# Small attentions: GpSimd subtracts the maximum, the exponential follows the transposes

## The diff under test

VectorE's part stays: it writes negated scores and the negated maximum. GpSimd now computes `neg_max - probs` in place for every tile, TensorE transposes this shifted score, and ScalarE's exponential reads the transposed tile in PSUM and writes `pt`; the copies by VectorE and ScalarE are gone. In layers 1 and 2 a step handles two tiles, with one exponential of 128x1024 for both (E = 2); in layer 3 one tile of 128x768 (E = 1). PSUM is dealt out anew: two score banks in layers 1 and 2 instead of four, one score buffer (of two banks) in layer 3 instead of two; two pairs of banks for transposed tiles. Tiles ahead: 4 in layers 1 and 2, 3 in layer 3. The places of chunks and mixes in the round are listed anew, by steps.

```diff
-        self.NSB = 4 // self.parts
-        self.ahead, self.max_ahead, self.exp_ahead = self.NSB, self.NSB, max(1, self.NSB - 1)
-        self.NPB = 8 // self.parts
+        self.NSB = 2 // self.parts
+        self.E = 2 // self.parts
+        self.NS = self.GT // self.E
+        self.ahead = 4 if self.parts == 1 else 3
+        self.NPB = 8 if self.parts == 1 else 4
...
+        for j in range(2 * self.UQ):
+            step = 2 * j + 4 if self.E == 2 else 4 * j + 6
+            now = step < self.NS
+            (self.before_turns if now else self.late_before)[step % self.NS] = ("av", j)
+            (self.after_turns if now else self.late_after)[step % self.NS] = ("back", j)
...
-L1 = Small("l1", 32, 8, 8, 512, 8.0 ** -0.5, 5, 6, 3)
-L2 = Small("l2", 16, 16, 16, 512, 0.25, 5, 7, 2)
-L3 = Small("l3", 16, 16, 16, 768, 1.0 / 16, 4, 9, 3)
+L1 = Small("l1", 32, 8, 8, 512, 8.0 ** -0.5, 2, 4, 2)
+L2 = Small("l2", 16, 16, 16, 512, 0.25, 2, 5, 1)
+L3 = Small("l3", 16, 16, 16, 768, 1.0 / 16, 2, 9, 3)
...
         if L.parts == 1:
-            s_bank = lambda g: sh.one(g % 4)[:, 0:PW].rearrange("p (c k) -> p c k", c=1)
+            s_bank = lambda g: sh.one(g % 2)[:, 0:PW].rearrange("p (c k) -> p c k", c=1)
         else:
-            s_bank = lambda g: sh.bank[g % 2][:, :, 0:PW]
+            s_bank = lambda g: sh.bank[0][:, :, 0:PW]
+        t_pair = lambda e: sh.bank[1 + e % 2][:, :, 0:PW]
...
+            with pool.Fori(0, B) as b:
+                for g in range(GT):
+                    pool.wait_ge(max_ready, TILE.after(b, g))
+                    pool.nop().then_inc(waits_taken_pool, 1)
+                    pool.tensor_tensor(probs[:, g % L.NPB, :], neg_max[:, g % L.NPB:g % L.NPB + 1].broadcast_to([P, SK]),
+                                       probs[:, g % L.NPB, :], ALU.subtract).then_inc(shifted, 1)
...
             def turn(it, g):
-                pe.wait_ge(exp_ready, TILE.after(it, g))
...
+                pe.wait_ge(shifted, SHIFT.after(it, g))
+                if g % E == 0:
+                    pe.wait_ge(pt_ready, EXPS.after(it, g // E - 2))
+                for s in range(KT):
+                    half, at = (g % 2, s) if L.parts == 1 else (s // TP, s % TP)
+                    last = pe.transpose(t_pair(g // E)[:, half, at * P:(at + 1) * P],
+                                        probs[:, g % L.NPB, s * P:(s + 1) * P], sh.ident[:])
+                last.then_inc(turned, 1)
...
             def round_of(it, first=False, last=False):
+                for e in range(L.NS):
+                    for g in range(e * E + L.ahead, (e + 1) * E + L.ahead):
+                        if g < GT:
+                            scores(it, g)
+                        elif not last:
+                            scores(it + 1, g - GT)
+                    if e in L.late_before and not first:
+                        mix(it - 1, L.late_before[e])
+                    if e in L.before_turns:
+                        mix(it, L.before_turns[e])
+                    for x in L.chunk_at.get(e, []):
                         if x in L.v_chunks or not last:
                             chunk(it, x)
+                    for g in range(e * E, (e + 1) * E):
+                        turn(it, g)
+                    if e in L.late_after and not first:
+                        mix(it - 1, L.late_after[e])
+                    if e in L.after_turns:
+                        mix(it, L.after_turns[e])
...
-            def exp(it, g):
-                act.wait_ge(max_ready, TILE.after(it, g))
-                to = probs[:, g % L.NPB, :].rearrange("p (c k) -> p c k", c=L.parts)
-                at = neg_max[:, g % L.NPB:g % L.NPB + 1]
-                act.activation(to, to, ACT.Exp, bias=at,
-                               scale=-1.0).then_inc(exp_ready, 1)
...
+            def exp(it, e):
+                j, h = e * E // 4, e * E % 4
+                act.wait_ge(turned, TURN.after(it, (e + 1) * E - 1))
+                act.wait_ge(mix_done, pt_free(it, j))
+                to = pt[:, j % 2, h:h + E, :, :].rearrange("p h s q -> p (h s) q")
+                act.activation(to.rearrange("p (c s) q -> p c s q", c=2), t_pair(e).rearrange("p c (s q) -> p c s q", s=TP),
+                               ACT.Exp).then_inc(pt_ready, 1)
```

More of the change, by code:

```diff
@@ L787, with __init__ @@
 class Small:
-    def __init__(self, name, heads, hd, kv_heads, keys, scale, mix_from, early_from, early_step):
+    def __init__(self, name, heads, hd, kv_heads, keys, scale, values_at, early_from, early_step):
         self.name, self.NH, self.HD, self.KVH, self.SK, self.scale = name, heads, hd, kv_heads, keys, scale
@@ L812, in __init__ @@
         for i, x in enumerate(self.v_chunks):
-            self.chunk_at.setdefault((3 if self.KT == 4 else 1) + i, []).append(x)
+            self.chunk_at.setdefault(values_at + i, []).append(x)
         for i, x in enumerate(self.early):
@@ L818, in __init__ @@
         self.n_mix = {x: n for n, x in enumerate(self.mixes)}
[L820 to L826, removed]
+        self.before_turns, self.after_turns, self.late_before, self.late_after = {}, {}, {}, {}
+        for j in range(2 * self.UQ):
[3 more added lines that the diff above has]
+            (self.after_turns if now else self.late_after)[step % self.NS] = ("back", j)
+        self.n_late = 2 * len(self.late_before) + 2
+        self.late_before[5 - self.E] = ("turn", 0)
+        self.late_after[5 if self.E == 1 else 3] = ("out", 0)
         self.CHUNK = Steps(len(self.v_chunks) + len(self.early), len(self.early))
@@ L846, in small_attention @@
 def small_attention(nc, sh, L, k_src, weights, cols_dram, rows_dram, mask_dram, gate_dram, dest):
-    HD, UQ, GT, KH, SK, KT, PW = L.HD, L.UQ, L.GT, L.KH, L.SK, L.KT, L.PW
+    HD, UQ, GT, KH, SK, KT, PW, E = L.HD, L.UQ, L.GT, L.KH, L.SK, L.KT, L.PW, L.E
     key_mask = L is not L1
@@ L853, in small_attention @@
     TILE = Steps(GT, 4)
-    TURN = Steps(GT * L.parts, L.NPB * L.parts)
-    PARTS = Steps(GT * L.parts // 2, 1)
+    SHIFT = Steps(GT)
+    TURN = Steps(GT, L.NPB)
+    EXPS = Steps(L.NS, 2)
     MIX = Steps(len(L.mixes), len(L.mixes))
@@ L895, in small_attention @@
                  "w_high w_split cols_ready gate_ready chunk_done chunk_high chunk_used q_full_ready q_high "
-                 "scores_ready max_ready exp_ready turned pt_copied_dve pt_copied_act mix_done mix_used "
-                 "attn_high inv_ready result_ready stack_loaded0 stack_loaded1 waits_taken_dve waits_taken_sp")
+                 "scores_ready max_ready shifted turned pt_ready mix_done mix_used "
+                 "attn_high inv_ready result_ready stack_loaded0 stack_loaded1 waits_taken_dve waits_taken_sp waits_taken_pool")
         (queries_stored, keys_stored0, keys_stored1, weights_loaded, small_loaded, x_loaded, src_loaded, mask_loaded, mask_copied, mask_row_steps, setup_done,
          w_high, w_split, cols_ready, gate_ready, chunk_done, chunk_high, chunk_used, q_full_ready, q_high,
-         scores_ready, max_ready, exp_ready, turned, pt_copied_dve, pt_copied_act, mix_done, mix_used,
-         attn_high, inv_ready, result_ready, stack_loaded0, stack_loaded1, waits_taken_dve, waits_taken_sp) = map(sem, names.split())
+         scores_ready, max_ready, shifted, turned, pt_ready, mix_done, mix_used,
+         attn_high, inv_ready, result_ready, stack_loaded0, stack_loaded1, waits_taken_dve, waits_taken_sp, waits_taken_pool) = map(sem, names.split())
         stack_loaded = (stack_loaded0, stack_loaded1)
         keys_stored = (keys_stored0, keys_stored1)
-        pt_copied = (pt_copied_dve, pt_copied_act)
         NSM = 2 + (L is L2)
@@ L908, in small_attention @@
         if L.parts == 1:
-            s_bank = lambda g: sh.one(g % 4)[:, 0:PW].rearrange("p (c k) -> p c k", c=1)
+            s_bank = lambda g: sh.one(g % 2)[:, 0:PW].rearrange("p (c k) -> p c k", c=1)
         else:
-            s_bank = lambda g: sh.bank[g % 2][:, :, 0:PW]
+            s_bank = lambda g: sh.bank[0][:, :, 0:PW]
+        t_pair = lambda e: sh.bank[1 + e % 2][:, :, 0:PW]
+        TP = PW // P
         m_bank = sh.one(7)
         bank_of = lambda x, start: sh.one(L.early.index(x)) if start else sh.one(6)
[L915 to L919, removed]
+        pt_free = lambda it, j: MIX.after(it, L.n_mix["av", j - 2]) if j >= 2 else \
+            MIX.after(it - 1, L.n_mix["av", j - 2 + halves])
         stack_count = lambda it, qd: (it * (UQ // 2) + qd // 2 + 1) * 16 * L.stack_dmas
@@ L1101, in mix @@
                 if kind == "av":
-                    for e in range(2):
-                        pe.wait_ge(pt_copied[e], PARTS.after(it, part_of(4 * j + 3, L.parts - 1) // 2))
+                    pe.wait_ge(pt_ready, EXPS.after(it, (4 * j + 3) // E))
                     pe.wait_ge(chunk_used, L.chunk_count(it, L.v_chunks[-1]))
@@ L1126, in round_of @@
             def round_of(it, first=False, last=False):
[L1127 to L1132, removed]
+                for e in range(L.NS):
```

(38 more changed lines are left out.)

## What the kernel has to compute

```python
# layer 1: 32 heads of 8, 8 key heads, 512 keys; layer 2: 16 heads of 16, 512 keys;
# layer 3: 16 heads of 16, 768 keys (512 context tokens + 256 of the stream)
scores = einsum(q, k) * scale + mask
attn = softmax(scores, axis=-1)
out = einsum(attn, v)
out = out.reshape(b, l, H) @ Wo + bo    # then residual; norms and MLPs are in other functions
```

## Baseline

| what | us |
|---|---|
| median of 3 runs (2221.72 to 2231.37) | 2224.85 |
| span of the profiled execution | 2221.8 |
| TensorE busy (matmul) in it | 1953.6 (88%) |
| VectorE busy | 1581.0 (71%) |
| ScalarE busy | 1289.0 (58%) |
| GpSimd busy | 548.1 (25%) |
| stretch with layer 1's small attention | 335 (1243 to 1578) |
| stretch with layer 2's | 185 (1646 to 1831) |
| stretch with layer 3's | 292 (1868 to 2160) |

### Profiler output for the unedited kernel

One profiled execution on the slowest core, in us unless ns is written; L12 is line 12 of the kernel. 1 busy time (PEld: TensorE's weight loads), 2 busy tenths in 40 slices (PEclk: granted clock), 3 DMA queues, 4 the chain that ended last, 5 costly groups with the idle time before them and its releaser, 6 DMA issues. The chain is left out here.

```text
span 2221.8 us, 52851 instructions
## 1 busy us (share of the span) xinstructions
PE 1953.6 (88%) x16584; PEld 1682.1 (76%) x16584; DVE 1581.0 (71%) x4169; ACT 1289.0 (58%) x2688; POOL 548.1 (25%) x979
## 2 busy tenths in 40 slices
PE   4999999999689999999979699999449985888868
PEld 3888898988578989888867577777337774777757
DVE  5766766767566767766765598798748884787765
ACT  2655555655255555655543488688337773766652
POOL 2444444444134444444431000000120002000001
PEclk7999999999799999999989799999769997999999
DMA  5000000000000000000010311110145415434320
GB/s 190 24 18 19 19 14 19 19 5 20 17 6 21 15 19 19 9 16 19 20 41 1 107 32 55 56 33 17 43 124 125 125 34 148 86 94 88 72 56 19
DMA packets 60090, 103.87 MB, mean 47 GB/s; under 512 B 8770, under 2 KB 32776, under 8 KB 59156
## 3 DMA queue, kind: packets, MB, share of 16 engines
q1 hardware_dynamic: 58916, 101.04, 16.4%
q10 hardware_dynamic: 1008, 0.70, 0.1%
HBM read 66.82 MB, written 18.87 MB: 39 GB/s over the span
## 5 line engine op out<-in xcount | busy, mean ns | idle before, releaser
L356 POOL TENSOR_TENSOR probs<-probs,denom 128x512 f32<-128x512 f32 x256 | 266.4, 1040 | 503.9 <-DVE denom L694 501.6
L683 DVE CUSTOM_DVE_ANT_0 junk<-bank,zeros,lk_pair 128x512 f32<-128x512 f32 x256 | 189.8, 746 | 43.6 <-PE bank L41 40.6
L1187 ACT ACTIVATE l1probs<-l1probs,l1neg_max 128x512 f32<-128x512 f32 x256 | 183.7, 722 | 50.5 <-DVE l1neg_max L1289 48.8
L571 ACT ACTIVATE probs<-bank,neg_max 128x512 f32<-128x512 f32 x256 | 176.0, 687 | 61.1 <-DVE neg_max L683 61.0
L1289 DVE CUSTOM_DVE_ANT_0 l1probs<-bank,l1mask 128x512 f32<-128x512 f32 x256 | 175.0, 686 | 33.4 <-PE bank L1083 27.4
L700 DVE TENSOR_TENSOR pt_lo<-bank,pt_hi 128x512 fp32r<-128x512 f32 x256 | 172.4, 674 | 6.5 <-ACT pt_hi L584 6.5
L584 ACT ACTIVATE pt_hi<-bank 128x512 fp32r<-128x512 f32 x256 | 152.4, 595 | 35.9 <-PE bank L466 35.9
L1094 PE MATMUL bank<-ident,l1probs 128*128 128x128 f32 x1024 | 161.1, 280 | 9.2 <-ACT l1probs L1187 6.1
L1289 DVE CUSTOM_DVE_ANT_1 l3probs<-bank,l3zeros 128x768 f32<-128x768 f32 x128 | 122.2, 955 | 60.0 <-PE bank L1083 57.5
L39 PE MATMUL bank<-pt_hi,v_hi 128*128 128x256 f32 x512 | 153.9, 300 | 7.9 <-DVE xs L670 5.7
L1094 PEld LDWEIGHTS bank<-ident,l1probs 128*128 128x128 f32 x1024 | 122.1, 143 | 41.5 <-issue 15.7
(11 more groups left out here) (378 smaller groups left out, 6045.3 us busy)
## 6 DMA issues: line engine op xcount, KB each, us to landing
raw<-in_packs_dram SPq DMA_DIRECT2D x17, 768.0 KB, 4.1
l3k_stack<-l_k_rows SPq DMA_DIRECT2D x48, 192.0 KB
l2k_stack<-l_k_rows SPq DMA_DIRECT2D x48, 128.0 KB
raw<-in_packs_dram SPq DMA_DIRECT2D x17, 277.0 KB, 2.7
wq_all<-in_wq_dram SPq DMA_DIRECT2D x2, 2048.0 KB, 8.0
l1q_stack<-l_q_rows SPq DMA_DIRECT2D x96, 32.0 KB
l2q_stack<-l_q_rows SPq DMA_DIRECT2D x48, 64.0 KB
l3q_stack<-l_q_rows SPq DMA_DIRECT2D x48, 64.0 KB
```

What stands on the lines that cost most here:

```text
L356: pool.tensor_tensor(probs[:, g % NPB, :], probs[:, g % NPB, :], denom[:, g % NPB:g % NPB + 1].broadcast_to([P, S]), ALU.mult)\
L571: act.activation(probs[:, g % NPB, :], s_bank(g), ACT.Exp, bias=neg_max[:, at], scale=SC0, accum_out=total[:, at]).then_inc(exp_ready, 1)
L683: dve.tensor_tensor_reduce(out=junk[:, g % 2, :], in0=s_bank(g), in1=zeros[:].broadcast_to([P, S]), scale=-SC0, scalar=lk_pair[:, b * QT + ...
L1187: act.activation(to, to, ACT.Exp, bias=at, scale=-1.0).then_inc(exp_ready, 1)
```

## On the chip

Slower: a run takes 3.9% more time than it did.

The changed kernel takes 2310.72 us (median of 4 runs, 2310.61 to 2316.60) against 2227.93 us of the kernel before in the same comparison: a ratio of 1.0388, 95% interval 1.0363 to 1.0412. It is slower by 83 us. The forecast, 2248 us within 2212 to 2275, has the direction and misses the size.

What follows compares the result with a forecast made beforehand. The prediction took TensorE to bound the small attentions. It added 17 us in the third stage (score waits), 4 in the first, 0 in the second and 2 for filling and draining, giving 2248 us, range 2212 to 2275.

Steps and rivals of the forecast that it cites:

- TensorE sets the pace and can win back at most its idle remainder: Small attentions: TensorE busy 311 of 335 us (first), 246 of 292 (third); at most 24 and 46 us can come back.
- the 311 and 246 us: TensorE's busy time before the change in the first stage (of 335 us) and the third (of 292 us).
- GpSimd would add latency and no bound: Small attentions: subtraction of 1.04 us per tile, 256 us in a 335 us stage, covered by tiles computed ahead.
- one score buffer makes the third stage wait for the maximum: Third stage: about 2.0 us a tile against 1.23 us for TensorE; 64 waits of 0.8 us, 51 us new idle.
- The sum: Third stage: 246 busy + 51 new idle + about 12 start and drain is 309 us against 292.
- 17 for the stage: Third stage: forecast 17 us slower, 309 us against 292.
- In the first stage +4 us, the second stage 0: First stage, two score buffers instead of four: smaller wait every second step, +4 us; second stage unchanged.
- The way to the other side: Mixing and projection matmuls hide score waits, copy waits vanish: some 39 us back, 2186 us; chance of faster 0.2.

## Review

### Why the prediction was right in direction and wrong in size

**The cause, outright.** The change costs 83 us in two nearly equal parts. About 44 us come from the load queue: with the chunks (projection matmuls put between the tiles) at their new places, and scores asked for further ahead in the third stage, its old order brings the query and key operands of the scores (the stacks) too late, and TensorE stands waiting for them. With only the queue's order altered, stacks ahead of the next round's source and ahead of the last store of keys, the changed kernel took 2266.3 us instead of 2310.7. About 37 to 40 us come from the score buffers that were given to the transposes: the kernel before with half its score buffers, and nothing else changed, took 2262.9 us against 2226.0. That the buffers cost the same inside the changed kernel is concluded, from stage times that agree within 4 us and from the run with half of the maximum left out, which took 2185.6 us; no run gave the changed kernel more score buffers.

**That TensorE sets the pace and can win back at most its idle remainder: right in the outcome, unsafe as a bound.** VectorE lost 160 us of work and ScalarE 218, and the time rose: the copies and exponentials taken from them had not been what ended the stages. But VectorE's maximum is on TensorE's path, since a score waits for it. With half of the maximum left out and the stacks loaded first, the first stage's TensorE was busy 300.0 us, where it was 320.9 with the whole maximum (same matmuls, granted clock 0.96 in both) and 311 before. Busy time contains waiting, so the 311 and 246 us that the forecast took as TensorE's work were no floor.

**That GpSimd would add latency and no bound: right for this kernel, with little to spare.** The operation was forecast at 1.04 us, with 1.00 us from start to start, and about 1.5 us for 768 columns. It measured 1.04, four in a row in 4.04 us, and 1.47. TensorE never waited for it by the trace, and with half of the subtraction left out the kernel was only 7 us shorter (2303.6 us). In the first stage four tiles took 4.55 us, 0.5 more than GpSimd needs; with half of the maximum left out they took 4.00 us and the subtractions ran back to back, so there GpSimd is the likely next limit.

**That one score buffer makes the third stage wait for the maximum: right, and near in size.** The forecast was a round of about 2.0 us a tile and 64 waits of 0.8 us, 51 us. It measured 1.91 us a tile and 62 waits with 42.8 us in total, 0.69 each. The sum then missed one thing: TensorE's busy time was taken as the 246 us of before, and came out at 266, with the stacks loaded first too. Part of that is the lower clock (0.92 granted instead of 0.99); not all of it need be, for the kernel before with half its score buffers was busy 267 us there at 0.96. With the stack waits taken away the stage was still 26.6 us longer than before from first to last maximum (301.9 against 275.3), where the forecast had 17 for the stage.

**"In the first stage +4 us, the second stage 0": mis-sized, the smaller part by the buffers.** Once the stack waits were gone, the first stage was 7.7 us longer than before and the second 4.0; in the kernel before with half its score buffers they were 10.6 and 4.3 us longer. In the first, four tiles took 4.55 us where the kernel before needs 4.37.

**The step that failed: the sum had no term for the load queue.** It went from the removed copies and the lost buffers straight to a time, and read the new places of the chunks as bookkeeping. It should have been asked of each load that TensorE needs what stands ahead of it in its queue, what that waits for, and how long before its use it now goes out. In the second stage the third quarter's stacks went out behind 1.25 MB of the next round's source, which waited for the last values chunk; that chunk moved from eight tiles before the score in need to two steps (four tiles) before it. TensorE waited 7.8, 7.1 and 4.5 us there, once in each round but the last, and 5.7, 4.0 and 4.0 us in the third stage, where the stacks stood behind a store of keys and the scores were asked for one tile further ahead. With the wait of 2.8 us in the first stage they were 36 us of the 44; most of the rest is the lower clock behind them (0.91 granted in the second stage, 0.97 with the stacks loaded first).

**The way to the other side, that mixing and projection matmuls hide the score waits: it did not come.** 62 of the third stage's 128 tiles waited. Those matmuls hide a wait only in the step they stand in. With a single buffer nothing can be saved up from a long step for the next short one, so the half of the steps that have only scores and transposes pays.

**What the move is worth without its price.** With the stacks loaded first, the changed kernel (2266.3 us) and the kernel before with as few score buffers (2262.9 us) cost the same within their intervals, 1.0157 to 1.0197 and 1.0137 to 1.0183. So trading ScalarE's exponential and the copies for a subtraction on GpSimd and one exponential out of PSUM is worth about nothing here beside the loss of the buffers that it needed. Whether it would gain with all score buffers kept was not tried; the eight PSUM banks are all dealt out.

### What to carry to other kernels

Before work is moved to an idle engine, ask what the move takes from the engine that sets the pace: here two PSUM buffers, which bought the transposes their room and made scores wait for the maximum of an earlier tile. When a schedule is dealt out anew, follow the load queue as if it were one more engine with its list in fixed order: for every operand on the critical engine, compare the time between its load's issue and its use with what the load takes behind other traffic, about 10 us here. Do not read a busy share as a floor: shorten what the engine waits for in a trial run, and see whether its busy time falls. A buffer count is tested alone in the old kernel in a few lines, and that run gave 37 of the 83 us.

### What was unexpected of the hardware

TensorE's clock fell without any long standstill. In the third small attention of the changed kernel with its stacks loaded first, after six waits of 0.57 to 0.64 us for a maximum in 15 us, with steps between them that did not wait (timeline and stretches):

```profile
2040.92 0.62 PE L1095 MATMUL bank<-l3k_stack,l3q_stack 65*128 65x384 f32 x2 [0.58 <-DVE l3neg_max L1288]
2041.37 0.82 PE L1105 MATMUL bank<-ident,l3probs 128*128 128x128 f32 x6
2042.83 0.62 PE L1095 MATMUL bank<-l3k_stack,l3q_stack 65*128 65x384 f32 x2 [0.64 <-DVE l3neg_max L1288]
2043.28 1.36 PE L1105 MATMUL bank<-ident,l3probs 128*128 128x128 f32 x6
```

```profile
2036.00:2043.00 7.00, 5.43 (x74) 4.44 (x75) 3.60 (x10) 3.14 (x5) 4.49 (x5) 1.00 0.61 86
2043.00:2047.00 4.00, 3.97 (x42) 3.02 (x46) 1.93 (x4) 0.95 (x2) 2.88 (x2) 0.57 0.00 0
```

Six transposes that took 0.82 us took 1.36, and the granted clock of the next 4 us was 0.57 on average, close to the lower of the two levels, 1.2 of 2.4 GHz; then it was 1.00 again. No longer wait stands in the 15 us ahead of the fall. In the kernel before the same stage ran at 1.00 from 1880 to 2140 us, with 44 waits for copies (29.0 us) in place of these. Over the stage's stretch the clock was 0.92 instead of 0.99, with 67 waits for the maximum of 0.68 us on average and no wait for stacks. Short waits do not always do this: the kernel before with half its score buffers had 65 of 0.49 us at 0.96, and the run with half of the maximum left out 68 of 0.27 us at 0.97. Which property of the waits decides is not shown, nor how much of the stage's 26.6 us is the clock's. The Trainium skill, page "TensorE: Matmul & The Clock Gate", section "Part 1: The HAM clock gate", says that "the default state is throttled, and activity releases the throttle". The rows agree: the clock fell while the engine kept stopping for the maximum, and it came back after gapless matmuls (3.97 of 4.00 us busy).

The stack loads are slow for their bytes: while TensorE waited for them in the second stage the DMA engines were occupied 98% and moved 135 GB/s, against 274 GB/s at 79% in the 5 us before, when the source was loaded. The source's last part landed 3.2 us into that wait; from then to its end the rate was 126 GB/s.
